# Cross-attention with 77 keys: scores in 32x32 tiles of TensorE, turned to rows by VectorE

**Trace summary.** One profiled execution on the slowest core, in us unless ns is written; L12 is line 12 of the kernel. 1 busy time (PEld: TensorE's weight loads), 2 busy tenths in 40 slices (PEclk: granted clock), 3 DMA queues, 4 the chain that ended last, 5 costly groups with the idle time before them and its releaser, 6 DMA issues.

```text
span 804.6 us, 13042 instructions
## 1 busy us (share of the span) xinstructions
PE 730.8 (91%) x4289; PEld 576.4 (72%) x4289; DVE 742.5 (92%) x994; ACT 447.9 (56%) x929; POOL 557.9 (69%) x391
## 2 busy tenths in 40 slices
PE   8899999989999879999989898999999989999795
PEld 7887767676777748687776757868687775868474
DVE  5589999999999979999999996989999997999976
ACT  5546655648455644548656554555845555455552
POOL 2046767869777675876778594785976767587976
PEclk9999999999999999999999987989999997999899
DMA  9310100211101120011102011020111102001012
GB/s 286 138 40 14 40 14 28 79 27 40 66 27 54 27 81 28 28 59 45 53 27 80 27 40 43 27 79 27 40 53 40 54 27 78 1 14 40 27 40 92
DMA packets 23727, 40.87 MB, mean 51 GB/s; under 512 B 4446, under 2 KB 4454, under 8 KB 23655
## 3 DMA queue, kind: packets, MB, share of 16 engines
q1 hardware_dynamic: 23639, 39.96, 14.9%
q10 hardware_dynamic: 16, 0.00, 0.0%
HBM read 23.18 MB, written 16.78 MB: 50 GB/s over the span
## 4 chain that ended last, share of the span: by engine, by line
DVE 48%; PE 33%; issue 15%; ACT 2%; DVEq 1%; DMA 1%; POOLq 0%; SPq 0%; POOL 0%
PE bank L347 19%; DVE rowsum L823 7%; DVE E L793 7%; PE bank L494 6%; PE bank L473 6%; DVE Y L879 6%; DVE E L814 4%; DVE bn L865 4%; DVE rowmax L803 4%; DVE xT_AT_lo L774 4%; DVE rowsum_eps L832 3%; DVE Y L857 2%; DVE QT_lo L781 2%; DVE exp_bias L811 2%; DVE inv_sum L841 1%
## 5 line engine op out<-in xcount | busy, mean ns | idle before, releaser
L638 ACT ACTIVATE PT<-bank 77x512 f32<-77x512 f32 x256 | 149.8, 589 | 206.0 <-PE bank L473 206.0
L983 POOL TENSOR_TENSOR E<-E,mask_f 128x1232 f32<-128x1232 f32 x64 | 173.7, 2714 | 117.5 <-ACT E L630 117.4
L993 POOL TENSOR_TENSOR E<-E,inv_sum 128x1232 f32<-128x1232 f32 x64 | 146.2, 2284 | 86.5 <-DVE inv_sum L841 85.2
L473 PEld LDWEIGHTS bank<-ident,E 128*77 128x77 f32 x1024 | 127.3, 151 | 75.2 <-issue 35.0
L473 PE MATMUL bank<-ident,E 128*77 128x128 f32 x1024 | 162.0, 284 | 5.1 <-ACT PT L638 3.5
L793 DVE TENSOR_TENSOR E<-bank,mask_bias 128x616 f32<-128x616 f32 x128 | 98.6, 777 | 15.4 <-PE bank L347 14.3
L972 POOL TENSOR_TENSOR x_bo<-x_in,bo_row 128x512 f32 (+1 forms) x64 | 100.6, 1583 | 14.2 <-DMA bo_row<-in_L_xattn_bo 14.2
L347 PE MATMUL bank<-Kd_hi,QT_lo 128*128 128x308 f32 x256 | 86.9, 340 | 9.9 <-issue 6.0
L879 DVE SCALAR_TENSOR_TENSOR Y<-Y,mean_var,g_row 128x512 f32<-128x512 f32 x64 | 92.0, 1437 | 0.2
L803 DVE TENSOR_REDUCE rowmax<-E 128x16 f32<-128x1232 f32 x64 | 91.0, 1422 | 0.6
L494 PE MATMUL bank<-PT,V_now 77*32 77x512 f32 x512 | 74.5, 661 | 18.4 <-DVE QT_lo L781 16.5
(11 more groups left out here) (82 smaller groups left out, 1317.7 us busy)
## 6 DMA issues: line engine op xcount, KB each, us to landing
x_in<-in_x SPq DMA_DIRECT2D x64, 256.0 KB, 2.7
out_y<-Y SPq DMA_DIRECT2D x64, 256.0 KB, 2.0
PT<-in_L_xattn_Wq SPq DMA_DIRECT2D x4, 256.0 KB, 5.1
PT<-in_L_xattn_Wk SPq DMA_DIRECT2D x4, 256.0 KB, 8.2
PT<-in_L_xattn_Wv SPq DMA_DIRECT2D x4, 256.0 KB, 5.8
PT<-in_L_xattn_Wo SPq DMA_DIRECT2D x4, 256.0 KB, 6.6
E<-in_ctx SPq DMA_DIRECT2D x1, 616.0 KB
Y<-in_mask_1x1xSxS_if SPq DMA_DIRECT2D x1, 616.0 KB, 10.5
```

The source lines that it names most:

```text
L473: last = nc.tensor.transpose(pt_bank(s, g)[0:SK, j * P:j * P + P], E[:, (t + 1) % 4, HG * g + j, :], ident[:, :])
L638: cp(PT[0:SK, HG * g:HG * g + HG, i * P:i * P + P], pt_bank(s, g)[0:SK, :].rearrange("p (j r) -> p j r", j=HG), ACT.Copy).then_inc(pt_read ...
L983: nc.gpsimd.tensor_tensor(out=e, in0=e, in1=mask_f[:, bass.ds(b_tile, 1), :] .broadcast_to((P, H, SK)), op=ALU.mult).then_inc(weighted, 1)
L993: nc.gpsimd.tensor_tensor(out=e, in0=e, in1=inv_sum[:, i, :].unsqueeze(2) .broadcast_to((P, H, SK)), op=ALU.mult).then_inc(probs_ready, 1)
```

**Old kernel.**

- time, three runs: 807.72 us median (806.95 to 812.35)
- span of the profiled execution: 804.6 us
- PE busy: 730.8 us (91%), 4289 matmul records
- PE weight loads busy: 576.4 us (72%)
- DVE busy: 742.5 us (92%), 994 instructions
- ACT busy: 447.9 us (56%), 929 instructions
- POOL busy: 557.9 us (69%), 391 instructions
- chain that ended last, by engine: DVE 48%, PE 33%, issue 15%, ACT 2%
- mean granted TensorE clock: 0.973 of full

**Computes.**

```python
# q: (4, 2048, 512); k = v = ctx: (4, 77, 512); mask: (1, 1, 2048, 77); H = 16, DK = 32
qh = _split_heads(q @ Wq.T + bq)
kh = _split_heads(k @ Wk.T + bk)
vh = _split_heads(v @ Wv.T + bv)
scores = jnp.einsum('bhqd,bhkd->bhqk', qh, kh) / scale
scores = jnp.where(mask == 0, -1e9, scores)
m = jnp.max(scores, axis=-1, keepdims=True)
e = jnp.exp(scores - m) * mask
probs = e / (jnp.sum(e, axis=-1, keepdims=True) + 1e-09)
attn = jnp.einsum('bhqk,bhkd->bhqd', probs, vh).transpose(0, 2, 1, 3).reshape(4, 2048, 512)
x = attn @ Wo.T + bo + q
mu = jnp.mean(x, -1, keepdims=True); var = jnp.mean((x - mu) ** 2, -1, keepdims=True)
return (x - mu) / jnp.sqrt(var + 1e-05) * ln_g + ln_b
```

**Modification.** The new kernel keeps 16 blocks of 512 rows and replaces most of the rest.

- The host passes x, the context, the weights and the mask transposed as well, so TensorE transposes nothing at the start nor in a block.
- Scores are made with the keys on the partitions: three rounds of 32 keys each, one round filling four PSUM banks. A round has 16 bf16 matmuls that bring in the mask bias and 16 float32 matmuls, each on a 32x32 tile of TensorE (row group r is head r of a group of four, column group c is the group of heads).
- VectorE turns the 32x32 blocks of PSUM into rows in E (TI), takes the row minimum of the negated scores (MX), and turns the 32x32 blocks of the probabilities back (TO). ScalarE makes one exponential per head and 128 rows of 77 columns, with the row sum accumulated by the same instruction. The multiplication by the mask is gone.
- The value product has 48 float32 matmuls of 256 columns on 32x32 tiles for each half block.
- The low part of x and the whole layer norm behind its statistics go to GpSimd. The output bias enters as a 13th matmul; Q and K have no low part any more.

The diff, cut to its core (sign by sign; `ring` is one PSUM buffer of four banks, used by the scores and by the value product):

```diff
-                def XT(i):
-                    if not has(bx):
-                        return
-                    pe.wait_ge(x_loaded[i], 16 * bx + 16)
-                    if i < 3 and has(bo_):
-                        pe.wait_ge(y_ready, 4 * bo_ + i + 2)
-                    elif i < 3 and bx:
-                        pe.wait_ge(q_ready, 4 * bx)
-                    if isinstance(bx, int) and bx == 1 and i == 2:
-                        pe.wait_ge(prep_act, prep_count("act", EARLY + LATE_IN_TURN))
-                    if i == 3:
-                        pe.wait_ge(xt_lo, 4 * bx + 1)
-                    for k in range(C):
-                        last = nc.tensor.transpose(xt_bank(i)[:, k * P:k * P + P], x_in[:, i, k * P:k * P + P],
-                                                   ident[:, :])
-                    last.then_inc(xt_ps, 1)
...
-                def S(t, half):
-                    if not has(bs):
-                        return
-                    tile = 4 * bs + t
-                    if t == 0 and half == 0:
-                        pe.wait_ge(q_ready, 4 * bs + 4)
-                    if not isinstance(tile, int) or tile:
-                        pe.wait_ge(biased, 2 * tile - 1 + half)
-                    if t == 0 and phase == 1:
-                        pe.wait_ge(kd_ready, 2 * (bs // BB) + half + 1)
-                    for g in (2 * half, 2 * half + 1):
-                        last = accumulate(scores_ps[:, g, 0:GK],
-                                          [(q[:, (phase - 1) % 2, g, t * P:t * P + P],
-                                            kd[:, g, :, :].rearrange("p j k -> p (j k)"))
-                                           for q, kd in ((QT_lo, Kd_hi), (QT_hi, Kd_lo), (QT_hi, Kd_hi))])
-                    last.then_inc(s_ps, 1)
-                def PTr(t, g):
-                    tile = 4 * bs + t - 3
-                    if not valid(tile):
-                        return
-                    if g == 0:
-                        pe.wait_ge(probs_ready, tile + 1)
-                        if isinstance(tile, int) and tile == 0:
-                            pe.wait_ge(prep_dve, prep_count("dve", len(PREP)))
-                    if pt_depth(s) == 1 and (not isinstance(tile, int) or tile or g):
-                        pe.wait_ge(pt_ready, 4 * tile + g)
-                    elif pt_depth(s) == 4:
-                        if t == 0:
-                            pe.wait_ge(biased, 2 * NT)
-                        else:
-                            pe.wait_ge(pt_ready, 4 * tile + g - 3)
-                    for j in range(HG):
-                        last = nc.tensor.transpose(pt_bank(s, g)[0:SK, j * P:j * P + P],
-                                                   E[:, (t + 1) % 4, HG * g + j, :], ident[:, :])
-                    last.then_inc(pt_ps, 1)
...
+        KT = sb("KT", [P, C, B, KP], FP32)
+        E = sb("E", [P, 2, R * QH * PITCH + 2 * DK], FP32)
+        PT_main = sb("PT_main", [P, 2, R, HQ, 2 * DK], FP32)
+        PT_tail = sb("PT_tail", [P, 2, 2, HQ, DK], FP32)
...
+        ring = es.enter_context(nc.psum_tensor("ring", [P, 4, 512], FP32))
+        proj = [es.enter_context(nc.psum_tensor(f"proj{i}", [P, 512], FP32)) for i in range(4)]
...
+            def Q(b, c):
+                if not has(b):
+                    return
+                if c == 0:
+                    pe.wait_ge(x_lo, 4 * b + 4)
+                if c < 2 and has(b - 3):
+                    pe.wait_ge(y_ready, 4 * (b - 3) + c + 1)
+                elif c >= 2 and has(b - 3):
+                    pe.wait_ge(y_ready, 4 * (b - 3) + c + 1)
+                elif has(b - 1):
+                    pe.wait_ge(q_ready, 4 * (b - 1) + c + 1)
+                products = [(WqT_lo, xT_hi), (WqT_hi, xT_lo), (WqT_hi, xT_hi)]
+                for n, (w, v) in enumerate(products):
+                    for k in range(C):
+                        last = mm(q_bank(c)[:, :], w[:, k, c * P:c * P + P], v[:, k, :],
+                                  start=(n == 0 and k == 0), stop=(n == 2 and k == C - 1))
+                last.then_inc(q_ps, 1)
+            def S_round(b, j):
+                if not has(b):
+                    return
+                kb, batch, cols = KBLOCK[j], b // BB, slice(b % BB * ROWS, (b % BB + 1) * ROWS)
+                if j == 0:
+                    pe.wait_ge(q_ready, 4 * b + 4)
+                    pe.wait_ge(mask_ready, min(2 * (b + 1), 2 * BB))
+                    if b == 0:
+                        pe.wait_ge(ident_ready, 1)
+                        pe.wait_ge(k_ready, C)
+                    if b >= 2:
+                        pe.wait_ge(a_lo, 4 * (b - 2) + 4)
+                    if b == 1:
+                        pe.wait_ge(turned, 6)
+                    if b == BB:
+                        pe.wait_ge(k_ready, 2 * C)
+                else:
+                    pe.wait_ge(turned, 6 * b + 2 * j)
+                for r in range(R):
+                    for c in range(C):
+                        mm(ring[DK * c:DK * c + DK, r, :], ident[DK * r:DK * r + DK, :],
+                           mask_bias[DK * r:DK * r + DK, kb, cols], start=True, stop=False,
+                           tile_position=(DK * r, DK * c))
+                for r in range(R):
+                    for c in range(C):
+                        last = mm(ring[DK * c:DK * c + DK, r, :],
+                                  KT[DK * r:DK * r + DK, c, batch, DK * kb:DK * kb + DK],
+                                  QT[DK * r:DK * r + DK, c, :], start=False, stop=True,
+                                  tile_position=(DK * r, DK * c))
+                last.then_inc(s_ps, 1)
+            def AV(b, h):
+                if not has(b):
+                    return
+                batch = b // BB
+                if b == 0 and h == 0:
+                    pe.wait_ge(v_placed, 16 * 24)
+                pe.wait_ge(back_ready, 4 * b + 2 * h + 2)
+                if h == 0:
+                    pe.wait_ge(turned, 6 * min(b + 2, NB))
+                else:
+                    pe.wait_ge(a_lo, 4 * b + 2)
+                for kb in range(3):
+                    for c in range(C):
+                        for r in range(R):
+                            rows = slice(DK * c, DK * c + DK)
+                            v, p = ((V_main[rows, kb, batch, r, :], PT_main[rows, h, r, :, DK * kb:DK * kb + DK])
+                                    if kb < 2 else (V_tail[rows, batch, r, :], PT_tail[rows, h, r // 2, :, :]))
+                            last = mm(ring[DK * r:DK * r + DK, c, 0:HW], v, p, start=(kb == 0), stop=(kb == 2),
+                                      tile_position=(DK * c, DK * r))
+                last.then_inc(av_ps, 1)
+            def OUT(b, t):
+                if not has(b):
+                    return
+                if b == 0 and t == 0:
+                    pe.wait_ge(wo_lo, 4)
+                    pe.wait_ge(bo_lo, 1)
+                    pe.wait_ge(ones_ready, 1)
+                if t % 2 == 0:
+                    pe.wait_ge(a_lo, 4 * b + t + 2)
+                pe.wait_ge(q_ready, min(4 * (b + 2), 4 * (NB - 1)) + t + 1)
+                if not has(b + 2) and has(b - 1):
+                    pe.wait_ge(y_ready, 4 * (b - 1) + t + 1)
+                mm(o_bank(t)[:, :], ones[:, :], bo_hl[:, :], start=True, stop=False)
+                for n, (a, w) in enumerate(((AT_hi, WoT_lo), (AT_lo, WoT_hi), (AT_hi, WoT_hi))):
+                    for k in range(C):
+                        last = mm(o_bank(t)[:, :], a[:, k, t * P:t * P + P], w[:, k, :], start=False,
+                                  stop=(n == 2 and k == C - 1))
+                last.then_inc(o_ps, 1)
+            Q_first()
+            K_first()
+            for m in range(NB + 2):
+                if m > 0:
+                    Q(m, 2), Q(m, 3)
+                OUT(m - 2, 0), AV(m - 2, 1), OUT(m - 2, 1)
+                S_round(m, 0), OUT(m - 2, 2)
+                S_round(m, 1), OUT(m - 2, 3)
+                S_round(m, 2)
+                if m == 0:
+                    K_rest(0), K_rest(1), K_rest(2), K_rest(3), V(0), V(1), V(2), V(3)
+                    pe.wait_ge(v_ready, B)
+                Q(m + 1, 0), Q(m + 1, 1), AV(m - 1, 0)
...
+        @block.scalar
...
+            def XH(b, k):
+                if not has(b):
+                    return
+                act.wait_ge(xT_loaded[k], 16 * (b + 1))
+                if b:
+                    act.wait_ge(q_ps, 4 * b)
+                cp(xT_hi[:, k, :], xT_in[:, k, :], ACT.Copy).then_inc(x_hi, 1)
+            def QE(b, c):
+                if not has(b):
+                    return
+                if b == 0 and c == 0:
+                    act.wait_ge(consts_loaded, 32)
+                act.wait_ge(q_ps, 4 * b + c + 1)
+                if b:
+                    act.wait_ge(s_ps, 3 * b)
+                cp(QT[:, c, :], q_bank(c)[:, :], ACT.Identity, bias=biases[:, c:c + 1]).then_inc(q_ready, 1)
```

(211 more changed lines are left out.)

997 lines of the change are left out of this document (247 added, 750 removed).

**Forecast.** TensorE was to stay the limit: 24 to 25 us of Q and output projection plus 18 of scores and values, 43 a block, 44 with waits. Sixteen blocks, 700 us, plus 35 for the edges gave 735 us, range 670 to 795.

**Outcome.** Run time went down by 17.8%.

| | before | after |
|---|---|---|
| time, median of 4 runs | 807.34 us (806.59 to 812.35) | 666.66 us (666.38 to 667.46) |
| ratio after to before | | 0.8217, 95% interval 0.8164 to 0.8271 |
| span of the profiled execution | 804.6 us | 664.3 us |
| mean granted TensorE clock | 0.973 | 0.932 |

The change is faster by 18%, a little more than the range allowed for. Four lines of the page of the kernel after: the busy time of the engines (busy us, share of the span, instructions) and the chain that ended last.

A forecast was written before the change was run, and what follows sets the result against it.

The forecast's parts named there:

- TensorE's tile work: Scores and values on TensorE: at 27 ns a record, a score round 2.6 us, a half block of values 5.2, together 18.
- The rival for the other side: TensorE's four row groups don't overlap: values twice 6 us, block about 51 us, kernel about 870; slower by over 1%: 0.10.
- TensorE stays as the limit: Steady block: TensorE at 43 us, 44 with some waits, still sets the time, above VectorE, ScalarE and GpSimd.
- the term for GpSimd: GpSimd per block: four normalisations at 2.3 us, the low part of x and the layer norm, about 34 us.
- The edges: Start and end of the kernel: first loads, first softmax with little for PE, and the drain add about 35 us.
- VectorE was put near 29 us a block: VectorE per block: turns and minima about 18.7 us; low parts, residuals, statistics and reciprocals about 10.
- ScalarE was put at 27 to 33: ScalarE per block: 64 exponentials at 0.28 us, perhaps 0.1 more for the sum, and 16 smaller pieces.

**Why the prediction was wrong in size.**

**Main cause.** A block of 512 rows fell from about 48 us to 35.2 because TensorE and VectorE, which shared the limit before, lost work. TensorE's transposes of the probabilities and of x were busy 202.9 us, 12.7 a block (162.0 and 40.9 us over 16 blocks). On VectorE the mask bias, the shift, the row sum and the centering were busy 351.8 us, 22 a block, and its turns of 32x32 blocks in their place are busy 220.2, 13.8 a block. These are sums of rows; no run made one of these exchanges alone. What sets the 35.2 us is GpSimd, busy 33.99 of 35 us in a steady stretch. Moving the four subtractions that make x's low part, 5 us a block, from GpSimd to VectorE took the kernel from 666.66 to 648.32 us, while leaving 3.65 us a block of TensorE's work out took it only to 663.59. The prediction was 735 us in a range of 670 to 795; the direction was right, and the measured time lies 3 us below the range.

**The step that failed first: TensorE's tile work.** The prediction had a round of scores at 2.6 us and a half block of values at 5.2, 18 us a block, from an issue rate of 27 ns for each load or matmul record. The trace of the kernel after has 1.50 and 2.06 us, 8.6 us a block (three rounds and two halves). The 192 load and matmul records of a half block go by in 2.06 us, 10.7 ns each: 27 ns was not a limit of issue. It fits the value product of the kernel before, whose eight loads and eight matmul records began within about 0.45 us. The trace gives their durations in ns (least, median, most) and the first and last start:

```profile
L494 PEld LDWEIGHTS bank<-PT,V_now x8: 106/108/109, 427.4 to 427.4; 77*32 77x32 f32 x8
L494 PE MATMUL bank<-PT,V_now x8: 592/604/617, 427.4 to 427.8; 77*32 77x512 f32 x8
```

All eight loads and the first four matmul records, one for each of the four column tiles, began between 427.35 and 427.40 us, twelve records in 0.05 us. The other four began only after 427.78, with no load in between. So 27 ns was the mean over a gap in which the four tiles were busy, and not a rate of issue. With all score matmuls on one row group the float32 part of a round took 5.0 us instead of 1.3 and the kernel 862.03 us; so the low cost rests on the sixteen tiles running side by side. The Trainium skill, "TensorEngine Tiling (Array Packing)", Key Properties, says that different tiles can load weights and multiply in parallel; the trace agrees, 1.3 against 5.0 us.

**The rival for the other side.** The prediction gave "the row groups don't overlap" 51 us a block and about 870 us (16 times 51 plus its 35 is 851). The mechanism does not happen in this change. That the kernel with the scores alone on one row group took 862.03 us is near 870 by luck: its value product stayed on sixteen tiles, where the 870 had it at 12 us a block, its blocks took 48.2 us and not 51, its edges were 89 us and not 35, and its granted clock was 0.86 from 155 to 578 us, against 0.99 in the kernel after.

**So "TensorE stays as the limit" failed too.** With TensorE at 33.8 us and not 43, the term for GpSimd, "about 34", which the prediction had right, became the longest. The two are so close that TensorE takes over at once when GpSimd is relieved. In three kernels with GpSimd at 24 to 29 us a block (x's low part moved, that without the layer norm's gain, and the centering moved with its queues put in order) the block stayed at 33.7 to 33.8 us and TensorE was busy 68 of 70 us.

**The edges were too small by two thirds, and that hid part of the first error.** The prediction gave 35 us for loads, first softmax and drain. Sixteen blocks of 35.2 us are 563, so the edges are 101 of the 664.3 us of the span. GpSimd was busy only 29.5 of the first 125 us: ScalarE's first exponentials started at 62.1 us although their minima stood at 43.2, because ScalarE had the query rows of the next block ahead of them in its queue and TensorE had put 22 us of key and value projections before those. Then the small copies of V went out one by one from one queue. With Q ahead of V and the keys the kernel took 658.17 us instead of 666.66; the same start, with x's low part moved, the copies split over two queues and the last two tiles normalised by VectorE, took 624.90. As a sum: the prediction's 16 times 43.75 plus 35 is 735; what was there is 16 times 35.2 plus 101, about 664. The block was 137 us too dear over the kernel and the edges 66 us too cheap. That the range was missed by 3 us only is luck: the measured block with the prediction's edges would have given 598 us.

**What held.** VectorE was put near 29 us a block and has 28.2 (451.9 over 16). ScalarE was put at 27 to 33 and has 29.4 (470.4 over 16). For its exponentials the Trainium skill, "ScalarE: Activation LUTs", What ACT_TABLE_LOAD costs, gives 280 ns and 0.833 ns a column with a pointer bias, 344 ns by estimate for 77 columns; the trace has 354. The turns by VectorE took 1.23 us for 1024 columns, 1.20 ns a column, near the 1.15 that the reduction of the kernel before had suggested. So a turn costs about what another pass over as many columns does (the minimum has 1.08 ns a column), and that is how VectorE could take over what TensorE's transposes did and still become shorter.

**What to carry to other kernels.**

Before one engine is named as the limit, price the others within a third of it by the same rows; here the engine that was "about 34" decided, since the one at "43" had been priced by records that were spaced by busy tiles (twelve in 0.05 us, then a gap of 0.4) and not by their issue. A fix that moves an operation across engines is also a change of two queues: ask what waits behind it on each, since the same instructions took 746.05 us in one order and 648.49 in another. And count the edges of a deep pipeline from the order of the queues in the first block, not as a round figure; they were 101 of 664 us.

**What the runs showed of the hardware.**

- Sixteen 32x32 tiles with float32 matmuls of 512 columns took 1.3 us as a set, and 5.0 on one row group at a mean clock of 0.75. Around these long rounds the granted clock fell to its lower level, while TensorE was busy without a break: 0.86 in the mean from 155 to 578 us, with TensorE busy 422.6 of those 423 us. In the kernel with Q's product left out it was 0.94 in the same stretch, and 0.99 in the kernel after.
- On GpSimd the operation with two column operands (subtract, multiply) took 2.08 us for 512 columns and the one with a second tensor 1.28; VectorE does the first in 0.54 us.
- A row sum kept by an exponential is an instruction of its own (194 ns). Exponentials of 77 columns with it start 0.34 us apart (16 pairs in 5.48 us); four of the same size without it took 1.10 us in the kernel before, 0.25 apart. So a row sum costs about 0.09 us and not its full 194 ns.
- GpSimd issued eight copies of 6.5 KB in 4.6 us and SyncE the same number in 7.1.
